# Eight-layer transformer block: 16-expert weights spread over the partitions by DMA instead of TensorE, with other routers and a regrouped last layer

## The edit

In the 16-expert layer the turned weights are kept in float32 (`combT`, 16 rows); for experts 2 to 15 (1 to 12 in the second sum) a DMA spreads one row over 128 partitions of SBUF, in groups with a semaphore each; the rows of experts 13 to 15 are kept for the second sum. For experts 0 and 1 (0 in the second sum) four matmuls with one column of the weights, repeated 128 times, as stationary and the identity as moving operand put the spread row in PSUM. The loops over experts are written out. All routers use the eight-largest instruction and a match-and-replace in place of reductions and comparisons. Preparation of the next layer's keys is moved ahead of the layer norm, GpSimd's split behind the weights. In the last layer the rest of 32 tokens is computed as two groups of two chunks in separate rows, the weighted rows are added with the tokens on the partitions, and the turn back at the end falls away.

```diff
         def top2_dve(link, values, E):
-            for pick in (first, second):
-                link(nc.vector.tensor_reduce(most[:], v[:, :, 0:E], X, ALU.max))
-                link(nc.vector.tensor_tensor(equal[:, :, 0:E], v[:, :, 0:E], wide(most[:], E), ALU.is_equal))
...
+        def top_dve(link, values, E):
+            for t in range(T):
+                ins = nc.vector.max(top8[:, t, :], values[:, t, 0:E])
+            link(ins)
+        def top2_dve(link, values, E):
+            link(nc.vector.tensor_copy(top_keys[:, :, 0:2], top8[:, :, 0:2]))
+            for t in range(T):
+                ins = nc.vector.match_replace(left[:, t, 0:E], top_keys[:, t, :], values[:, t, 0:E], NO_KEY)
+            link(ins)
...
-            for k in range(3):
-                part = parts5[:, :, k * E5:(k + 1) * E5]
-                link(nc.vector.tensor_copy(part, comb[:]))
-                if k < 2:
-                    link(nc.vector.tensor_tensor(comb[:], comb[:], part, ALU.subtract))
...
-            l6_prepare_pe(pe)
-            l6_value_pe(pe, 0)
-            warm_pe(3, 8)
+            l6_value_pe(pe, 1)
+            warm_pe(3, 14)
             pe.wait_ge(comb_parts, 1)
-            for t in range(T):
-                ins = nc.tensor.transpose(bank(5).bitcast(BF16)[0:3 * E5, t * P:(t + 1) * P], parts5[:, t, :], identb[:])
+            pe.wait_ge(l6_key, 1)
+            l5_weight_pe(pe, 0, 0)
+            for t in range(T):
+                ins = nc.tensor.transpose(bank(6)[0:E5, t * P:(t + 1) * P], comb[:, t, :], ident[:])
             ins.then_inc(comb_parts_ps, 1)
+            l5_weight_pe(pe, 0, 1)
...
-            nc.tensor.matmul(bank(4 + slot), pick5[:, e, :] if static else pick5[:, bass.ds(e, 1), :], comb5T[:],
-                             start=True, stop=True).then_inc(l5_weight[phase], 1)
+            for t in range(T):
+                ins = nc.tensor.matmul(bank(4 + e)[:, t * P:(t + 1) * P], comb[:, t, e:e + 1].broadcast_to([P, P]), ident[:],
+                                       start=True, stop=True)
+            ins.then_inc(l5_weight[phase], 1)
...
+        L5_GROUPS = (((2, 3, 4), (5, 6, 7, 8, 9), (13, 14, 15, 10, 11, 12)), ((1, 2, 3, 4), (5, 6, 7, 8, 9, 10, 11, 12), ()))
+        def l5_wide_sp(sp, phase, group):
+            for e in L5_GROUPS[phase][group]:
+                if phase == 0 and 10 <= e < 13:
+                    sp.wait_ge(l5_scaled[0], e - 8 + 1)
+                sp.dma_start(l5_wide(phase, e), combT[e:e + 1, :].unsqueeze(1).broadcast_to([1, P, N])).then_inc(l5_wide_loaded[group], 16)
...
             pool.wait_ge(l6_key, 1)
+            pool.wait_ge(comb_rows, 1)
             split_parts(pool, nc.gpsimd, link, k6_parts, key6, l6_k_parts)
...
+            l5_first_sp(sp)
             l6_k_stack_sp(sp)
+            l5_second_sp(sp)
             l6_sp(sp)
...
-            ins = nc.tensor.matmul(bank(7), y7, spread7[:, slot, :], start=first, stop=False)
+            for t in range(T):
+                ins = nc.tensor.matmul(quarters(7)[:, t, :], spread7[:, slot, t * P:(t + 1) * P], y7,
+                                       start=(first and t == 0), stop=False)
...
-            for s, n in enumerate((P, NS7)):
-                for c in range(4):
-                    ins = nc.tensor.matmul(bank(4)[0:n, s * D:(s + 1) * D], hidden7T[:, c, s * P:s * P + n], w27[slot][:, c, :],
-                                           start=(c == 0), stop=(c == 3))
+            for c in range(4):
+                nc.tensor.matmul(bank(4)[:, 0:D], hidden7T[:, c, 0:P], w27[slot][:, c, :], start=(c == 0), stop=(c == 3))
+            for step in range(2):
+                for half in range(2):
+                    c, rows = 2 * half + step, slice((2 * slot + half) * NS7, (2 * slot + half + 1) * NS7)
+                    ins = nc.tensor.matmul(bank(4)[rows, D:2 * D], hidden7T[:, c, P:CAP7], w27[slot][:, c, :],
+                                           start=(step == 0), stop=(step == 1))
...
-            pe.wait_ge(l7_outT, 1)
-            for t in range(T):
-                ins = nc.tensor.transpose(bank(4)[:, t * P:(t + 1) * P], out7T[:, t * P:(t + 1) * P], ident[:])
-            ins.then_inc(l7_turned, 1)
```

More of the change, by code:

```diff
@@ L511, in l0_pool @@
             nc.gpsimd.tensor_copy(A_head[:], A_all[:, 1, :]).then_inc(l0_A, 1)
-            rev_pool()
+            keys_pool()
             l4_const_pool()
@@ L518, in l0_pool @@
                 nc.gpsimd.tensor_copy(A_head[:], A_all[:, bass.ds(h, 1), :].rearrange("p a c -> p (a c)")).then_inc(l0_A, 1)
-        rev = sb("rev", [P, T, 16])
+        NO_KEY = -3.0e38
+        top8 = sb("top8", [P, T, 8])
+        top_keys = sb("top_keys", [P, T, 8])
         logits = sb("logits", [P, T, 16])
@@ L525, in build @@
         left = sb("left", [P, T, 16])
-        equal = sb("equal", [P, T, 16])
-        first = sb("first", [P, T, 16])
-        second = sb("second", [P, T, 16])
         chosen = sb("chosen", [P, T, 16])
         comb = sb("comb", [P, T, 16])
-        most = sb("most", [P, T])
-        peak = sb("peak", [P, T])
         total = sb("total", [P, T])
@@ L541, in build, with keys_pool @@
         gate_exp = sem("gate_exp")
[L543 to L546, removed]
-        def top2_dve(link, values, E):
-            v = values
-            for pick in (first, second):
-                link(nc.vector.tensor_reduce(most[:], v[:, :, 0:E], X, ALU.max))
-                link(nc.vector.tensor_tensor(equal[:, :, 0:E], v[:, :, 0:E], wide(most[:], E), ALU.is_equal))
[L554 to L561, removed]
+        def keys_pool():
+            nc.gpsimd.memset(top_keys[:], NO_KEY).then_inc(constants, 1)
+        def top_dve(link, values, E):
+            for t in range(T):
+                ins = nc.vector.max(top8[:, t, :], values[:, t, 0:E])
+            link(ins)
+        def top2_dve(link, values, E):
+            link(nc.vector.tensor_copy(top_keys[:, :, 0:2], top8[:, :, 0:2]))
+            for t in range(T):
+                ins = nc.vector.match_replace(left[:, t, 0:E], top_keys[:, t, :], values[:, t, 0:E], NO_KEY)
+            link(ins)
         def shift_dve(link, values, E):
-            link(nc.vector.tensor_reduce(peak[:], values[:, :, 0:E], X, ALU.max))
-            nc.vector.tensor_tensor(shifted[:, :, 0:E], values[:, :, 0:E], wide(peak[:], E), ALU.subtract).then_inc(gate_shifted, 1)
+            nc.vector.tensor_tensor(shifted[:, :, 0:E], values[:, :, 0:E], top8[:, :, 0:1].broadcast_to([P, T, E]), ALU.subtract).then_inc(gate_shifted, 1)
         def gate_act(act, n, E):
@@ L569, in gate_act, with weights_dve @@
             nc.scalar.activation(gate[:, :, 0:E], shifted[:, :, 0:E], ACT.Exp).then_inc(gate_exp, 1)
-        def weights_dve(link, E, eps_of_all=0.0, eps=0.0):
-            link(nc.vector.tensor_tensor(comb[:, :, 0:E], gate[:, :, 0:E], chosen[:, :, 0:E], ALU.mult))
+        def weights_dve(link, E, eps_of_all=0.0, eps=0.0, among=None):
+            if among is None:
+                link(nc.vector.scalar_tensor_tensor(out=comb[:, :, 0:E], in0=left[:, :, 0:E], scalar=NO_KEY, in1=gate[:, :, 0:E],
+                                                    op0=ALU.is_equal, op1=ALU.mult))
+            else:
+                link(nc.vector.tensor_tensor(comb[:, :, 0:E], gate[:, :, 0:E], among[:, :, 0:E], ALU.mult))
             link(nc.vector.tensor_reduce(total[:], comb[:, :, 0:E], X, ALU.add))
@@ L645, in l1_dve @@
                                          bg1[:].unsqueeze(1).broadcast_to([P, T, E1]), ALU.add))
+            top_dve(link, logits, E1)
             shift_dve(link, logits, E1)
+            top2_dve(link, logits, E1)
             dve.wait_ge(gate_exp, 1)
-            top2_dve(link, gate, E1)
             weights_dve(link, E1)
@@ L926, in l3_dve @@
             link(nc.vector.tensor_copy(logits[:, :, 0:E3], bank(6)[:, 0:T * E3].rearrange("p (t e) -> p t e", t=T)))
+            top_dve(link, logits, E3)
             shift_dve(link, logits, E3)
+            top2_dve(link, logits, E3)
             dve.wait_ge(gate_exp, 2)
-            top2_dve(link, gate, E3)
             weights_dve(link, E3, eps_of_all=1e-9)
@@ L1356, in build @@
         idle5 = sb("idle5", [P, T])
+        peak5 = sb("peak5", [P, T])
         parts5 = sb("parts5", [P, T, 3 * E5], BF16)
@@ L1376, in build @@
         l5_used = [sem("l5_used"), sem("l5_used_o")]
+        l5_wide_loaded = [sem("l5_wide_loaded_a"), sem("l5_wide_loaded_b"), sem("l5_wide_loaded_c")]
+        L5_GROUPS = (((2, 3, 4), (5, 6, 7, 8, 9), (13, 14, 15, 10, 11, 12)), ((1, 2, 3, 4), (5, 6, 7, 8, 9, 10, 11, 12), ()))
+        L5_KEPT = {13: 8192, 14: 8704, 15: 11776}
         l5_qkv = sem("l5_qkv")
@@ L1388, in l5_const_pool @@
                                              pattern=[[-1, E5], [0, P]], channel_multiplier=1))
+            nc.gpsimd.memset(parts5[:], 0.0)
             nc.gpsimd.memset(comb5T[:], 0.0).then_inc(constants, 1)
@@ L1425, in l5_router_dve @@
             dve.wait_ge(ln_rows, 6 * T)
```

(144 more changed lines are left out.)

21 lines of the change are left out of this document (2 added, 19 removed).

## The program it belongs to

```python
logits = xn @ sn - sigmoid(gates)            # xn, sn: unit rows, unit columns
gated = relu(logits)
mask = gated > 0, or the top 2 of logits where no expert is active
w = softmax(where(mask > 0, gated, -inf))     # (tokens, 16)
def moe_proj(p):
    y = einsum('nc,ech->neh', x, p)
    return einsum('ne,neh->nh', w, y)
q, k, v = moe_proj(q_proj), moe_proj(k_proj), moe_proj(v_proj)
o = softmax(q k^T / sqrt(128)) v              # per batch
z = einsum('ne,nh->enh', w, o)
out = einsum('enh,ehc->nc', z, o_proj)
```

## Baseline

| what | us |
| --- | --- |
| median of 3 runs | 606.68 |
| profiled execution | 608.5 |
| its span on the core | 606.8 |
| TensorE busy in the span | 535.5 |
| VectorE busy in the span | 335.1 |
| 16-expert layer: normed rows begin, at | 325.51 |
| last part of the weights done, first sum's first matmul, at | 342.01, 344.71 |
| first sum ends, second sum's first matmul, second ends, at | 391.9, 405.36, 423.3 |

### Its profile

The page is one execution under the profiler, slowest core; times in us unless marked ns, Lnnn a source line. Parts: engine busy times, 40 slices in busy tenths (PEclk is TensorE's granted clock), DMA queues, the critical chain, the costliest instruction groups (busy, mean ns, idle before and its releaser), DMA issues.

```text
span 606.8 us, 8101 instructions
## 1 busy us (share of the span) xinstructions
PE 535.5 (88%) x2716; PEld 333.5 (55%) x2733; DVE 335.1 (55%) x813; ACT 189.5 (31%) x366; POOL 77.5 (13%) x198
## 2 busy tenths in 40 slices
PE   4999999999987778987877599979879999889996
PEld 3676666766654355453634265558334444457884
DVE  2544566666664548958577622246566665355442
ACT  2444443354422235435311100020134444113331
POOL 1420000005011200002021430000132222100000
PEclk9999999999998799988998799999799999969999
DMA  8730000000000650000003155200260000003330
GB/s 205 164 81 2 0 1 1 1 1 0 2 1 0 173 135 0 1 1 0 1 1 58 23 61 60 41 0 1 32 130 2 1 0 1 2 0 105 104 105 17
DMA packets 27713, 22.91 MB, mean 38 GB/s; under 512 B 8915, under 2 KB 20963, under 8 KB 27683
## 3 DMA queue, kind: packets, MB, share of 16 engines
q1 hardware_dynamic: 27683, 22.53, 16.9%
HBM read 17.74 MB, written 0.26 MB: 30 GB/s over the span
## 4 chain that ended last, share of the span: by engine, by line
PE 73%; DVE 16%; ACT 4%; issue 3%; POOL 2%; DMA 1%; DVEq 0%; POOLq 0%; SPq 0%; ACTq 0%; another core or an unknown queue 0%
PE PS L1479 10%; PE PS L347 9%; PE PS L321 9%; PE PS L899 5%; PE PS L335 5%; DVE max L1860 4%; PE PS L2169 3%; PE PS L1773 3%; PE PS L2182 3%; PE PS L1763 2%; ACT room L316 2%; PE PS L168 2%; PE PS L327 1%; PE PS L1327 1%; PE PS L2149 1%
## 5 line engine op out<-in xcount | busy, mean ns | idle before, releaser
L316 ACT ACTIVATE room<-PS 128x512 f32<-128x512 f32 (+7 forms) x119 | 56.9, 499 | 153.8 <-PE PS L1479 41.1
L1479 PE MATMUL PS<-weight_room,room 128*128 (+2 forms) x256 | 62.8, 390 | 1.0 <-DVE room L1501 0.9
L321 PE MATMUL PS<-ctxT,room 96*128 96x512 f32 x128 | 61.5, 603 | 0.1
L407 DVE TENSOR_REDUCE row_max<-PS 128x1 f32<-128x1024 f32 x32 | 39.2, 1225 | 39.8 <-PE PS L321 39.8
L347 PE MATMUL PS<-room,ctx_rows 128*96 128x256 f32 x256 | 57.9, 379 | 0.8 <-ACT room L316 0.8
L466 ACT ACTIVATE room<-PS,neg_max 128x1024 f32<-128x1024 f32 x32 | 35.7, 1115 | 57.7 <-DVE neg_max L409 57.7
L1479 PEld LDWEIGHTS PS<-weight_room,room 128*128 128x128 f32 x256 | 40.8, 194 | 21.2 <-issue 5.4
L347 PEld LDWEIGHTS PS<-room,ctx_rows 128*96 128x96 f32 x256 | 41.2, 163 | 16.4 <-issue 3.5
L168 PE MATMUL PS<-pick,identb 128*128 128x512 bf16 x150 | 41.6, 424 | 0.6 <-issue 0.2
L1860 DVE TENSOR_REDUCE max<-PS 128x1 f32<-128x512 f32 x64 | 41.0, 686 | 0.6 <-PE PS L1748 0.2
L1931 ACT ACTIVATE room<-PS 128x1024 f32<-128x1024 f32 x32 | 31.0, 1021 | 32.1 <-PE PS L1763 31.1
(11 more groups left out here) (401 smaller groups left out, 815.8 us busy)
## 6 DMA issues: line engine op xcount, KB each, us to landing
weight_room<-in_L_ffn_W SPq DMA_DIRECT2D x24, 256.0 KB, 3.1
room<-room SPq DMA_DIRECT2D x9, 256.0 KB
room<-weight_room SPq DMA_DIRECT2D x9, 96.0 KB
room<-comb5T SPq DMA_DIRECT2D x1, 768.0 KB
weight_room<-in_L_xattn_Wout SPq DMA_DIRECT2D x1, 512.0 KB, 8.5
weight_room<-in_L_ffn_We SPq DMA_DIRECT2D x1, 512.0 KB
wf<-in_L_xattn_W_f SPq DMA_DIRECT2D x1, 512.0 KB, 5.3
weight_room<-in_L_xattn_Wq SPq DMA_DIRECT2D x1, 448.0 KB, 5.5
```

Source lines behind the costliest of these rows:

```text
L316: return nc.scalar.activation(dst, src, ACT.Copy)
L321: ins = nc.tensor.matmul(bank(2 * (t % 2) + half), T_head[:, t * P:(t + 1) * P], ctxT[:, half * 512:(half + 1) * 512], start=True, stop=True)
L407: link(nc.vector.tensor_reduce(row_max[:, t:t + 1], PS[:, 2 * (t % 2):2 * (t % 2) + 2, :], mybir.AxisListType.XY, ALU.max))
L1479: ins = nc.tensor.matmul(bank(t)[:, 0:width], scaled[:, slot, t * P:(t + 1) * P], w[:, e, :] if static else w[:, bass.ds(e, 1), :], start= ...
```

## Timing with the edit

| | before | after |
| --- | --- | --- |
| median, us | 605.19 | 756.03 |
| lowest to highest | 603.02 to 610.48 | 753.5 to 759.7 |
| span of the profiled execution | 606.8 | 751.8 |
| TensorE busy | 535.5 | 535.4 |
| mean granted clock in the span | 0.956 | 0.859 |

What follows compares the result with a forecast made beforehand. In the 16-expert layer VectorE was taken to bound the router and TensorE the two expert sums; -9 -2 -4.4 -3 +4.5 -4.5, about -18 us, gave 588 us, range 574 to 603.

Steps and rivals of the forecast that it cites:

- 9 us in the router: 16-expert layer's router: without GpSimd's split alongside, a shorter top-2 search and fewer small operations, weights ready about 9 us sooner.
- the first expert's clock: First sum of the 16-expert layer: first expert took 4.61 us at half-speed clock; no idle stretch ahead, 2 us back.
- the two sums over the experts: 16-expert layer: no broadcast matmuls (3.5 us), value matmuls moved into the router (0.9 us); second sum saves another 3 us.
- 4.5 in the last layer: Last layer: copy and turn back fall away, 1.4 us; four-way split of the rest saves about 0.4 us per expert, eight experts.
- 4 to 5 us of waits for the broadcasts: 16-expert layer's sums: stalls for 26 broadcasts of 256 KB, with the key's copies on the same queue, cost 4 to 5 us.
- strongest way to the other side: Broadcasts reading one partition at half of 61 GB/s: 8.6 us each, time near 740 us; slower by over 1% given 0.13.
- The order of the queue: SyncE's queue: the key's copies may still run when the second batch of broadcasts is issued; part of the 4 to 5 us.
- The other three routers: Routers outside the 16-expert layer: hidden behind TensorE work before, so their change gives nothing.

## Review

### Why the prediction was wrong

The forecast was 588 us, from 9 us in the router, 2 for the first expert's clock, 4.4 and 3 in the two sums over the experts, 4.5 in the last layer, less 4 to 5 us of waits for the broadcasts. The time was 756 us. The main cause is the rate at which a DMA reads one partition of the on-chip memory: 27 to 32 GB/s here.

- **The failing step is the 4 to 5 us for the waits.** VectorE waited 172.8 us for the 26 broadcasts. Each read one partition of the on-chip memory, all 16 DMA engines together got 27 to 32 GB/s out of it, and 256 KB took 8.1 us on average where an expert of the first sum needs 2.6 us and one of the second about 1. With nothing changed but what is read, 16 neighbouring partitions gave 103 GB/s and 620.6 us, 16 partitions spread out 192 GB/s and 594.5 us, all 128 partitions 353 GB/s and 585.7 us. That is the main cause, and it is shown. The 4 to 5 us would have fitted a fast read: with each row stored to memory outside the core and read from there at 306 GB/s, VectorE waited 6.2 us.
- **The profile before had the hint, and it was given 13%.** The copies of the key, which write eight partitions, moved 61 GB/s with the DMA engines half busy. The forecast named the right mechanism as its strongest way to the other side: half of that from one partition, 8.6 us for each broadcast, near 740 us. The 4 to 5 us were worked out from no row; a stretch with broadcasts as slow as the slowest row should have been the main case.
- **The order of the queue, from which the forecast took its stalls, was right in kind.** In the changed kernel it does not stand out: the four broadcasts ahead of the second sum's first wait took 10.7 us each beside the key's copies, the first three of the first sum 10.3 without them. With faster broadcasts it shows: with eight copies of each row kept on chip, four partitions apart, and each broadcast reading all eight, the second sum waited 19.9 us, and 6.85 us once its transfers were put ahead of the key's copies, for which the next layer then waited 17 us.
- **The router was right.** The weights were to come 9 us sooner and came 9.5 us sooner (10.9 against 20.4 us from the stage's start). In the kernel before with nothing changed but a later start of GpSimd's split of the key, the two VectorE passes of 2.0 us fell to 0.2 us. With TensorE's dummy matmuls still running until 332.33, 1.7 us after the weights were ready, the first matmul of the sum came 8.2 us sooner.
- **The first expert was right.** 2 us were to come back from its half-speed clock. With the spreading by matmuls put back into the changed kernel it took 2.85 us against 4.61, at a granted clock of 1.00. In the changed kernel the clock was lost again later: in the 15 us from 346 TensorE did nothing and the granted clock was 0.50, and the mean over the span fell from 0.956 to 0.859.
- **The two sums were near, where the broadcasts were fast.** Without a matmul for each expert's row they were to save 3.5 and 3 us. With the rows read from memory outside the core the last 14 experts of the first sum took 36.4 us, with spreading matmuls 38.9; the second sum took 15.7 and 17.9.
- **The last layer was mis-sized.** 4.5 us were forecast; the stage fell from 80.1 to 68.4 us, and alone on the kernel before the new layer brought 7.9 us by the medians and a stage of 70.0 us. Three parts can be read: the end without copy and turn (9.9 to 7.9 us from the last expert's first matmul to the add), a pair of experts in 13.4 us and not 14.4, and the time to the second expert's gather, 23.3 us before and 17.2 with the DMA spread left out. In that stretch TensorE was granted half the clock from 531 to 534 and from 540 to 546 us before (0.50), and the full clock throughout in the other. Why the clock fell in the one is not settled: a kernel with the old last layer and only a later split of the key took 76.3 us for the stage.
- **The other three routers** were forecast to give nothing. The four new routers alone brought 6.2 us by the medians, and the profile of the 16-expert layer shows 5.3 of them (101.7 to 96.4 us); that fits, but one profile of each kernel cannot exclude a microsecond elsewhere.
- **The balance.** The sixth stage, the 16-expert layer, lost 156.4 us, the last one gave 11.7. Without the DMA spread, the rest of the change makes the kernel 3.6% faster than before, at 585.3 us. That this is near the 588 forecast for the whole is in part luck: it has neither the 6.5 us from spreading without matmuls nor the 4 to 5 us of waits, and its last layer gained more than was forecast.

### What to carry to other kernels

A broadcast out of one partition of the on-chip memory by DMA ran at the rate of that partition's small group, here 27 to 32 GB/s, with all 16 engines on it: price it by bytes over that rate before anything else, and spread with a selector matmul (a matmul with a constant that picks the row; 0.21 us for 128x512 here, and the fastest kernel measured by the medians, 585.3 us), or read the row from memory outside the core (306 GB/s, 592.6 us). A DMA share of 0.9 with 31 GB/s was the sign of such a limit in the profile. The key's copies, at 0.52 and 61 GB/s, look like the same limit on the side that is written, since at the same share the version with eight copies of each row moved 151 GB/s; no run changed these copies, so this is not shown. Where a change bundles a bad part with good ones, take them apart: 20 us of gain lay under 170 us of loss.

### What the runs showed that was not expected

The rate followed where the partitions lie, and not how many there are: 16 neighbours gave 103 GB/s and 16 that lie four apart 192 GB/s, with the same bytes, the same number of transfers and a DMA share of 0.93 and 0.95.

The last stage, with the same code, took 80.1 us in the profile of the kernel before and 76.3 us with the later split of the key alone, which lies two stages ahead. Whether executions of one kernel differ as much in this stage, no run shows. With the new router and the new last layer together it was between 68.4 and 69.1 us in all but one of the profiles (74.5 us with the second sum's transfers put ahead of the key's copies).

With GpSimd's split of the key moved behind the router, and nothing else changed, the kernel gained 12.0 us by the medians, while its profiled execution, the slowest of four, shows a 16-expert layer only 1.0 us shorter: 5.1 us were won up to the end of the first sum, and then the granted clock fell to 0.55 at the start of the second, where it had been 1.00 before. A profile of one execution can hide most of what a change gives.
